# Opening of an attention and feed-forward kernel rebuilt: two load queues, early table load, weights quantised on GpSimd, products of ones first

**Trace summary.** One profiled execution on the slowest core, in us unless ns is written; L12 is line 12 of the kernel. 1 busy time (PEld: TensorE's weight loads), 2 busy tenths in 40 slices (PEclk: granted clock), 3 DMA queues, 4 the chain that ended last, 5 costly groups with the idle time before them and its releaser, 6 DMA issues.

```text
span 196.9 us, 4141 instructions
## 1 busy us (share of the span) xinstructions
PE 165.3 (84%) x1294; PEld 139.5 (71%) x1294; DVE 162.8 (83%) x770; ACT 117.6 (60%) x258; POOL 121.8 (62%) x272
## 2 busy tenths in 40 slices
PE   0578777998999999999999999999999777848312
PEld 0457656877797979797979888888889666736201
DVE  1468677897999999999999999999999968855621
ACT  0323344477868686868685959586867637463420
POOL 3010657895796878787777878787868693750220
PEclk9999999999999999999999999999999969997975
DMA  6701022201022326241508160708040422403222
GB/s 166 203 1 53 14 70 80 73 10 58 0 64 73 91 69 101 64 113 50 134 27 112 51 158 8 163 0 137 0 107 14 97 53 53 60 23 80 68 49 70
DMA packets 36773, 13.88 MB, mean 70 GB/s; under 512 B 19088, under 2 KB 36624, under 8 KB 36752
## 3 DMA queue, kind: packets, MB, share of 16 engines
q1 hardware_dynamic: 36752, 13.62, 29.9%
HBM read 7.32 MB, written 2.10 MB: 48 GB/s over the span
## 4 chain that ended last, share of the span: by engine, by line
PE 74%; ACT 7%; DVE 7%; issue 4%; DMA 3%; SPq 2%; POOLq 1%; POOL 1%; DVEq 0%
PE bank L801 11%; PE bank L814 10%; PE bank L760 9%; PE bank L781 7%; PE bank L823 7%; PE bank L768 7%; PE bank L744 7%; PE bank L752 5%; PE bank L732 3%; PE bank L788 3%; PE bank L834 3%; PE bank L796 2%; DMA wo_s<-in_L_xattn_wo 2%; DMA hqT<-hq 1%; ACT hr L685 1%
## 5 line engine op out<-in xcount | busy, mean ns | idle before, releaser
L659 ACT ACTIVATE y<-bank,conv_bias,taps 128x256 f32<-128x256 f32 x48 | 25.4, 563 | 18.9 <-PE bank L814 11.2
L801 PE MATMUL bank<-xqT,w1T 128*128 128x256 f32 x96 | 25.1, 401 | 0.0
L685 ACT ACTIVATE hr<-bank,round_s,scale_s 128x512 f32<-128x512 f32 x32 | 23.0, 773 | 2.9 <-DVE scale_s L597 2.9
L398 POOL TENSOR_SCALAR hq<-hr 128x1024 bf16<-128x1024 f32 x16 | 16.8, 1048 | 11.7 <-ACT hr L685 11.7
L590 DVE TENSOR_REDUCE am<-bank 128x2 f32<-128x1024 f32 x16 | 19.5, 1219 | 5.3 <-PE bank L823 5.3
L814 PE MATMUL bank<-xqT,w1T_tap 128*128 128x256 f32 x96 | 23.3, 378 | 0.0
L565 DVE SCALAR_TENSOR_TENSOR y<-bank,taps,y 128x252 f32<-128x252 f32 x48 | 21.1, 465 | 2.6 <-ACT y L659 2.3
L760 PE MATMUL bank<-qk,tab 64*128 64x256 f32 x128 | 19.1, 419 | 4.0 <-ACT qk L638 4.0
L834 PE MATMUL bank<-w2T,hqT 128*128 128x128 bf16 x128 | 10.2, 224 | 12.6 <-issue 9.4
L814 PEld LDWEIGHTS bank<-xqT,w1T_tap 128*128 128x128 f32 x96 | 18.2, 190 | 2.6
L801 PEld LDWEIGHTS bank<-xqT,w1T 128*128 128x128 f32 x96 | 18.3, 205 | 2.1
(11 more groups left out here) (94 smaller groups left out, 417.9 us busy)
## 6 DMA issues: line engine op xcount, KB each, us to landing
x_in<-in_x SPq DMA_DIRECT2D x16, 128.0 KB, 2.5
ctx_in<-in_ctx SPq DMA_DIRECT2D x16, 128.0 KB, 2.7
x_res<-in_x SPq DMA_DIRECT2D x16, 128.0 KB, 2.6
result<-res SPq DMA_DIRECT2D x16, 128.0 KB, 2.1
w_in<-in_L_ffn_w SPq DMA_DIRECT2D x2, 256.0 KB, 3.7
hqT<-hq SPq DMA_TRANSPOSE x16, 2.7
tab<-in_table SPq DMA_DIRECT2D x1, 232.0 KB, 2.7
wq_s<-in_L_xattn_wq SPq DMA_DIRECT2D x1, 64.0 KB, 3.0
```

Source lines behind the costliest of these rows:

```text
L659: last = sc.activation(y[:, c.slot, j], hid_tile(j), ACT.Identity, bias=conv_bias[:, j:j + 1], scale=taps[:, j, 1:2])
L685: last = sc.activation(hr[:, c.slot, t], bank67[:, t], ACT.Identity, bias=round_s[:, 0:1], scale=scale2_s[:, c.slot, t:t + 1])
L801: last = mm(hid_tile(j), w1T[:, j], xqT[:, c.slot, :, 1:L + 1], start=True, stop=True)
```

**Old kernel.**

- median of 3 runs: 197.89 us (197.73 to 199.96)
- the profiled execution: 198.68 us, its span 196.9 us
- mean granted TensorE clock: 0.965 of full
- TensorE busy: 165.3 us, 84%
- VectorE busy: 162.8 us, 83%
- GpSimd busy: 121.8 us, 62%
- ScalarE busy: 117.6 us, 60%
- chain that ended last: PE 74%, ACT 7%, DVE 7%, issue 4%, DMA 3%

**Reference program.**

```python
# attention: n = layernorm(x)
Q, K, V = n @ wq, ctx @ wk, ctx @ wv            # split in 16 heads of Dh = 8
corr = irfft(rfft(Q) * conj(rfft(K)))           # over the 8 features and 64 positions of a sequence
top_vals, top_idx = top_k(corr, 4)
w = softmax(top_vals)
out = sum_i w[i] * V rolled by top_idx[i] along Dh
x = x + out @ wo
# feed-forward, weights: ternary; activations: 8 bits
def weight_quant(w):
    scale = 1.0 / clip(mean(abs(w)), 1e-5)
    return clip(round(w * scale), -1, 1) / scale
h = act_quant(layernorm(x)) @ weight_quant(w1).T    # 128 -> 512
h = silu(depthwise_conv(h, conv_w) + conv_b)        # 3 taps along the sequence
x = x + act_quant(h) @ weight_quant(w2).T           # 512 -> 128
```

**Change tried.** Loads are issued from two queues: the identity, wq, wk and the rest of the table by ScalarE, the others by SyncE, with the semaphores split by tensor. ScalarE does one small copy ahead of its first task, which brings its table load forward. TensorE does seven products of ones at its start. The quantisation of w1 and w2 and the scaling of the taps go from VectorE to GpSimd, the copies of the transposed weights from VectorE to ScalarE, and the weight tasks stand in the lists as tasks of chunk 0. The lists of all engines are reordered, and the lags of VectorE and TensorE get an offset of 25 and 16 steps, in which those engines have nothing but the one early task. In `shift`, one more wait is written ahead of its operation.

```diff
-LAST_LAG = 8
+LAST_LAG = 33
...
             def load_res(c):
+                if c.has(2):
+                    sp.wait_ge(s_x2, c.number - 1)
                 sp.dma_start(x_res[:, c.slot], at_chunk(x_h, c)).then_inc(res_loaded[c.slot], 16)
 
             def turn_hq(c):
...
                 sp.wait_ge(s_out, c.number + 1)
                 sp.dma_start(at_chunk(out_h, c), res[:, c.slot]).then_inc(out_stored[c.slot], 16)
 
-            def load_weights():
-                sp.dma_start(tab[:, :], table).then_inc(s_table, 16)
-                sp.dma_start(w1_in[:, :, :], w1.rearrange("(j p) d -> p j d", p=128)).then_inc(s_w12, 16)
-                sp.dma_start(w2_in[:, :], w2).then_inc(s_w12, 16)
-                for w_s, w in ((wq_s, wq), (wk_s, wk), (wv_s, wv), (wo_s, wo)):
-                    sp.dma_start(w_s[:, :], w).then_inc(s_wqkvo, 16)
-                sp.dma_start(taps_in[:, :, :], conv_w.rearrange("(j p) o k -> p j (o k)", p=128)).then_inc(s_conv, 16)
-                sp.dma_start(conv_bias[:, :], conv_b.rearrange("(j p) -> p j", p=128),
-                             allow_slow_non_contiguous=True).then_inc(s_conv, 16)
+            def load_wvo(c):
+                if not c.has(1):
+                    sp.dma_start(wv_s[:, :], wv).then_inc(s_wvo_in, 16)
+                    sp.dma_start(wo_s[:, :], wo).then_inc(s_wvo_in, 16)
+
+            def load_ffn(c):
+                if not c.has(1):
+                    sp.dma_start(w1_in[:, :, :], w1.rearrange("(j p) d -> p j d", p=128)).then_inc(s_w12, 16)
+                    sp.dma_start(w2_in[:, :], w2).then_inc(s_w12, 16)
+                    sp.dma_start(taps_in[:, :, :], conv_w.rearrange("(j p) o k -> p j (o k)", p=128)).then_inc(s_conv, 16)
+                    sp.dma_start(conv_bias[:, :], conv_b.rearrange("(j p) -> p j", p=128),
+                                 allow_slow_non_contiguous=True).then_inc(s_conv, 16)
 
             def at_chunk(a, c):
                 return a[c.number]
 
             def step(at):
-                for task, lag in ((load_x, 0), (load_res, 4), (turn_hq, 7), (load_ctx, 0), (store, 8)):
+                for task, lag in ((load_res, 3), (load_ctx, 1), (load_wvo, 2), (load_x, 0), (turn_hq, 8),
+                                  (load_ffn, 1), (store, 10)):
                     if c := at(lag):
                         task(c)
-                        if task is load_ctx and c.number == 0:
-                            load_weights()
 
...
-            pool.memset(ones[:, :], 1.0).then_inc(s_const, 1)
+            pool.memset(ones[:, :], 1.0).then_inc(s_ones, 1)
...
+            def quant_w1(c):
+                if not c.has(1):
+                    pool.wait_ge(s_wscale, 1)
+                    pool.tensor_scalar(w1_q[:, :, :], w1_in[:, :, :], w_scale[:, 0:1], ROUND, ALU.mult, ALU.add).then_inc(s_w1r, 1)
+                    pool.wait_ge(s_w1r, 1)
+                    pool.tensor_scalar(w1_in[:, :, :], w1_q[:, :, :], -ROUND, -1.0, ALU.add, ALU.max).then_inc(s_w1c, 1)
+                    pool.wait_ge(s_w1c, 1)
+                    pool.tensor_scalar(w1_q[:, :, :], w1_in[:, :, :], 1.0, None, ALU.min).then_inc(s_w1q, 1)
+
+            def quant_w2(c):
+                if not c.has(1):
+                    pool.tensor_scalar(w2_q[:, :], w2_in[:, :], w_scale[:, 1:2], ROUND, ALU.mult, ALU.add).then_inc(s_w2r, 1)
+                    pool.wait_ge(s_w2r, 1)
+                    pool.tensor_scalar(w2_in[:, :], w2_q[:, :], -ROUND, -1.0, ALU.add, ALU.max).then_inc(s_w2c, 1)
+                    pool.wait_ge(s_w2c, 1)
+                    pool.tensor_scalar(w2_q[:, :], w2_in[:, :], 1.0, None, ALU.min).then_inc(s_w2q, 1)
+
+            def scale_taps(c):
+                if not c.has(1):
+                    pool.wait_ge(s_conv, 32)
+                    pool.tensor_scalar(taps[:, :, :], taps_in[:, :, :], w_base[:, 0:1], None, ALU.mult).then_inc(s_taps, 1)
+                    pool.wait_ge(s_taps, 1)
+                    for j in range(JP):
+                        for k in range(3):
+                            last = pool.tensor_scalar(w1_tap[:, j, k], w1_q[:, JV + j], taps[:, JV + j, k:k + 1], None, ALU.mult)
+                    last.then_inc(s_wtap, 1)
+
             def step(at):
-                for task, lag in ((hit_pairs, 3), (round_x, 5), (roll_sum, 3), (quant_x, 5), (near_heads, 3),
-                                  (quant_h, 7), (spread, 3), (variances, 0), (roots, 0), (norm2, 4), (prob, 2),
-                                  (hit, 2)):
+                for task, lag in ((quant_w1, 2), (roll_sum, 3), (scale_taps, 4), (quant_h, 7), (near_heads, 3),
+                                  (variances, 0), (roots, 0), (quant_w2, 2), (norm2, 4), (spread, 3), (prob, 2),
+                                  (round_x, 4), (hit, 2), (quant_x, 4), (hit_pairs, 2)):
...
-            def weight_quant():
-
-                dve.wait_ge(s_w12, 32)
-                vec.tensor_reduce(w_abs[:, 0:1], w1_in[:, :, :], AX.XY, ALU.add, apply_absolute_value=True).then_inc(s_wabs, 1)
-                vec.tensor_reduce(w_abs[:, 1:2], w2_in[:, :], AX.X, ALU.add, apply_absolute_value=True).then_inc(s_wabs, 1)
-                dve.wait_ge(s_wq_mean, 1)
-                vec.scalar_tensor_tensor(wq_mid[:, :], bank3[:, 0:128], -1.0 / D, wq_s[:, :], ALU.mult, ALU.add).then_inc(s_wq_mid, 1)
-                dve.wait_ge(s_wmean, 1)
-                vec.tensor_scalar(w_base[:, :], bank2[:, 0:2], 1.0 / (F * D), CLIP, ALU.mult, ALU.max).then_inc(s_wbase, 1)
-                dve.wait_ge(s_wbase, 1)
-                vec.reciprocal(w_scale[:, :], w_base[:, :]).then_inc(s_wscale, 1)
-                dve.wait_ge(s_conv, 32)
-                vec.tensor_scalar(taps[:, :, :], taps_in[:, :, :], w_base[:, 0:1], None, ALU.mult).then_inc(s_weights, 1)
-                dve.wait_ge(s_wscale, 1)
-                vec.tensor_scalar(w1_q[:, :, :], w1_in[:, :, :], w_scale[:, 0:1], ROUND, ALU.mult, ALU.add).then_inc(s_wr, 1)
-                vec.tensor_scalar(w2_q[:, :], w2_in[:, :], w_scale[:, 1:2], ROUND, ALU.mult, ALU.add).then_inc(s_wr, 1)
-                dve.wait_ge(s_wr, 2)
-                vec.tensor_scalar(w1_in[:, :, :], w1_q[:, :, :], -ROUND, -1.0, ALU.add, ALU.max).then_inc(s_wc, 1)
-                vec.tensor_scalar(w2_in[:, :], w2_q[:, :], -ROUND, -1.0, ALU.add, ALU.max).then_inc(s_wc, 1)
-                dve.wait_ge(s_wc, 2)
-                vec.tensor_scalar(w1_q[:, :, :], w1_in[:, :, :], 1.0, None, ALU.min).then_inc(s_wq, 1)
-                vec.tensor_scalar(w2_q[:, :], w2_in[:, :], 1.0, None, ALU.min).then_inc(s_wq, 1)
-                dve.wait_ge(s_wq, 2)
-                for j in range(JP):
-                    for k in range(3):
-                        last = vec.tensor_scalar(w1_tap[:, j, k], w1_q[:, JV + j], taps[:, JV + j, k:k + 1], None, ALU.mult)
-                last.then_inc(s_wtap, 1)
-
-            def weight_copies():
-                dve.wait_ge(s_w1T_ps, 1)
-                vec.tensor_copy(w1T[:, :, :], bank67[:, 0, 0:JV * 128].rearrange("p (j n) -> p j n", j=JV)).then_inc(s_weights, 1)
-                dve.wait_ge(s_w2T_ps, 1)
-                vec.tensor_copy(w2T[:, :, :], bank67[:, 1].rearrange("p (j n) -> p j n", j=JT)).then_inc(s_weights, 1)
-                dve.wait_ge(s_wtapT_ps, 1)
-                for j in range(JP):
-                    last = vec.tensor_copy(w1T_tap[:, j], bank45[:, j, 0:3 * 128].rearrange("p (k n) -> p k n", k=3))
-                last.then_inc(s_weights, 1)
+            def center_wq(c):
+                if not c.has(1):
+                    dve.wait_ge(s_wq_mean, 1)
+                    vec.scalar_tensor_tensor(wq_mid[:, :], bank3[:, 0:128], -1.0 / D, wq_s[:, :], ALU.mult, ALU.add).then_inc(s_wq_mid, 1)
+
+            def weight_sums(c):
+                if not c.has(1):
+                    dve.wait_ge(s_w12, 32)
+                    vec.tensor_reduce(w_abs[:, 0:1], w1_in[:, :, :], AX.XY, ALU.add, apply_absolute_value=True)
+                    vec.tensor_reduce(w_abs[:, 1:2], w2_in[:, :], AX.X, ALU.add, apply_absolute_value=True).then_inc(s_wabs, 1)
+
+            def weight_bases(c):
+                if not c.has(1):
+                    dve.wait_ge(s_wmean, 1)
+                    vec.tensor_scalar(w_base[:, :], bank67[:, 0, 0:2], 1.0 / (F * D), CLIP, ALU.mult, ALU.max).then_inc(s_wbase, 1)
+                    dve.wait_ge(s_wbase, 1)
+                    vec.reciprocal(w_scale[:, :], w_base[:, :]).then_inc(s_wscale, 1)
 
...
-                for task, lag in ((drop, 3), (moments1, 1), (lags, 3), (below, 3), (peak2, 7), (inv_below, 3),
-                                  (shift, 3), (grow, 3), (unit2, 7), (same, 3), (total, 3), (scale2, 7),
-                                  (inv_total, 3), (conv_left_4, 6), (peak1, 5), (conv_left_5, 6), (unit1, 5),
-                                  (scale1, 5), (conv_right_5, 6), (conv_right_4, 6), (spectrum, 2), (stats1, 0),
```

(129 more changed lines are left out.)

**Outcome.** Run time went up by 3.6%.

The changed kernel took 204.81 us (median, 204.11 to 206.74) where the kernel before took 197.81 us (197.58 to 199.96) beside it. The ratio is 1.036, with a 95% interval of 1.031 to 1.041, so the change makes the kernel 3.6% slower.

A forecast was written before the change was run, and what follows sets the result against it. The prediction took one chunk's serial chain to bound the opening, and TensorE, with VectorE level, the kernel from about 60 us. It summed 197.9 - 5.6 + 0.3 = 192.6 us, range 189.8 to 196.2.

The forecast's parts named there:

- The steady part stays as it is: Steady part, from about 60 us: TensorE and VectorE keep their work; mixT may come some 4 us later; no time change.
- The lists are mostly turned round the step's border: Steady part: the reordering mostly rotates each list across the step's border; the real move is spread behind GpSimd's norm.
- The first correlations come at 11.4 us, 5.6 us earlier: Opening: one chunk's shortened serial chain brings the first correlations to 11.4 us instead of 17.03, a gain of 5.6 us.
- Of that lead only 0.3 us are taken back: Chunks after the opening: moved weight transposes, and quantising steps on GpSimd holding prob and mixT, cost 0.3 us together.
- a pile-up of the first chunks: Before the steady part: the first chunks pile up and can eat the opening's gain; no size or own chance given.
- The way to the other side: GpSimd: spread or what follows comes 0.8 us late in about 14 chunks, 11 us more, 204 us; slower kernel 0.05.

**Why the prediction was wrong.**

The forecast was 192.6 us, a gain of 2.7%; measured were 204.8 us, 3.6% slower. Between the traced executions the change costs 6.3 us where a gain of 5.3 us was forecast. Of this difference of 11.6 us the longer step makes 5.2 us, the part of the opening's lead that is lost by chunk 5 makes 4.7 us, and the longer end 1.8 us.

**Main cause.** The reordered lists put GpSimd's mixT product (128x512, the weights by which a chunk's V is mixed), 1.04 to 1.09 us long, at the moment when VectorE does two tiny operations, grow and out_unit, on tiles in SBUF. VectorE is held until the product is done: 1.01 us for one of them instead of 0.21. VectorE had less than that to spare in a step. So it replaced TensorE as what sets the step, and the step rose from 9.50 to 10.02 us, 5.2 us over the ten steps from chunk 5 to 15. With the new lists put alone into the kernel before, the step was 10.01 us and the kernel 4.0% slower. With nothing but grow and out_unit moved behind the next tap of the convolution in the changed kernel, the step was 9.52 us, the ratio 1.020 instead of 1.036. With the old lists on VectorE, GpSimd and ScalarE and the new opening the step was 9.50 us and the ratio 0.993. The longer loop through GpSimd's list is ruled out as the cause of the step, since that list was left alone when the step came back.

The size fits. In the changed kernel VectorE is busy for the whole step of 10.01 us. Taking the 0.80 us of the hold off leaves 9.21 us, below TensorE's 9.52. So 0.3 us of the hold vanish in VectorE's slack and 0.5 us show in the step. With the two operations moved, VectorE was busy for 38.99 of 40 us, 9.27 us in a step.

The Trainium skill, "SBUF — State Buffer", section "Who interferes with whom", says that a VectorE instruction with two inputs in SBUF contends with a GpSimd instruction that reads SBUF, as does one in a two-port mode, which tensor_scalar can enter, and that the one issued later "fully blocks". The traces agree: grow has two SBUF inputs and is held 0.80 us; out_unit is a tensor_scalar and is held 0.81 us when mixT starts first; and the tap, with one input in PSUM, is not held (0.87 us for two beside mixT, 0.85 us elsewhere).

**What failed, step by step.**

- *The steady part stays as it is, since mixT may come some 4 us later before its reader on TensorE waits.* This is the step that failed, a term put at nothing. In the steady part the slack was there: mixT came 4.2 us later behind the transforms, ended at 90.96 us and was read at 91.96 us. But mixT was priced only by who reads it. Beside it VectorE was held for 0.80 us in each step, which cost 5.2 us over ten steps. What VectorE would be doing at the new moment wasn't looked up.
- *The lists are mostly turned round the step's border.* As order this is so. As timing it wasn't harmless: the new lists alone also delayed the filling by 3.4 us, almost all between chunks 3 and 4. There the reader did wait for mixT, 1.47 us, and the rest goes with a granted clock of 0.76 and 0.90 in place of 1.00. In the changed kernel the same wait, 1.46 us at 33.33 us, stands beside a loss of 1.3 us between chunks 3 and 4. No run takes that wait away alone.
- *The first correlations come at 11.4 us, 5.6 us earlier.* Right in this trace: 11.23 us, with the table load at 3.10 us and the transforms at 1.13 us. Part of it was luck. With the same opening, and nothing but grow and out_unit moved, these transforms took 2.08 us and the first correlations came at 12.35 us.
- *Of that lead only 0.3 us are taken back, for the moved transposes of the weights and for a hold of prob and mixT by the quantising steps.* Wrong. Of the 5.7 us at chunk 1, 0.6 are left at chunk 4. The prediction named both ways of losing it, the quantising steps on GpSimd and a pile-up of the first chunks, but the term was far too small, as the durations of the six steps weren't estimated. They take 8.3 us (2.7 on VectorE) and stand ahead of the first prob, which starts at 21.07 us as before although its input is ready at 15.35 us. With the old lists, and max and min replaced by products, the steps took 2.6 us less, prob came 3.1 us earlier and chunk 5 2.3 us earlier. With old lists and new opening nothing of the lead was left at chunk 5 (52.44 against 51.52 us). With the new lists the opening was worth 4.0 us there, so its worth depends on the lists.
- *The way to the other side*, the task that makes mixT 0.8 us late in each of some 14 chunks, which gives 204 us. It named the right task, and the time only by luck: in the steady part not mixT's reader waited, but VectorE beside it, and the step grew by 0.5 us, not 0.8. The chance of a slower kernel, 5%, was far too low.

**What stays open.** The end is 1.8 us longer in the changed kernel, 2.9 us shorter with the old lists and the new opening. One more hold falls there in the changed kernel (out_unit took 1.09 us at 169.26 us), and the stretches at a lower clock fall differently. The share of each was not measured. Open too is the rest of the loss with grow and out_unit moved: four of its six executions took 2.4 us longer than the traced one.

**What to carry to other kernels.**

A change of order on GpSimd is priced by two questions: who waits for the result, and what VectorE does while it runs. A 16-element operation with two SBUF inputs that fell on a 1 us product of GpSimd took 1.01 us here in place of 0.21, and all of it beyond VectorE's slack of 0.3 us showed in the step. What helped was to put an operation that reads PSUM there. A lead in the opening counts only at the chunk where the steady part begins: follow it chunk by chunk, and price what is moved to another engine by that engine's rows.

**What the runs showed of the hardware.**

- A GpSimd tensor_scalar of 128x512 float32 took 0.69 us as product and addition and 0.62 us as addition and product, but 1.94 us as addition and max. With one operation alone it took 1.50 us, min or product (1.51). VectorE took 0.42 to 0.48 us for each of the same three steps.
- The seven products of ones kept TensorE busy from 0.98 to 4.34 us in each kernel that has them, yet chunk 0's transforms took 1.13 us in the changed kernel, where they began at 7.97 us, 2.08 us with grow and out_unit moved (8.31 us), and 1.13 us again with the old lists (8.59 us). The products don't fix the clock of what follows.
- The granted clock in the end differs between profiles of nearly the same work: 0.74 and 0.66 at 160 and 175 us before, 1.00 at both with the old lists and the new opening, whose end was 2.9 us shorter. With the quantisation moved to VectorE as well it was 0.66 and 0.73 again, and the end 0.2 us longer than before.
